# The scatters of the source order: 144 of them moved from ahead of the attention fetches to behind them

**Profile.** The page is one execution under the profiler, slowest core; times in us unless marked ns, Lnnn a source line. Parts: engine busy times, 40 slices in busy tenths (PEclk is TensorE's granted clock), DMA queues, the critical chain, the costliest instruction groups (busy, mean ns, idle before and its releaser), DMA issues.

```text
span 3062.2 us, 50372 instructions
## 1 busy us (share of the span) xinstructions
PE 2548.3 (83%) x11184; PEld 1406.8 (46%) x11185; DVE 1932.4 (63%) x5568; ACT 774.2 (25%) x2148; POOL 2050.7 (67%) x2080
## 2 busy tenths in 40 slices
PE   6789839999997978878678999999999968777771
PEld 2423215555555655555433444555555533333330
DVE  6089929999999877777773000355555555555557
ACT  0249814444443111111123333222222200000000
POOL 2048867777776777777777770577777767777771
PEclk7579969999998899899889999999999966777775
DMA  1010010000002333333443443567666643333333
GB/s 56 6 41 0 11 47 5 5 5 5 5 5 36 105 105 105 104 105 104 75 141 127 150 150 149 180 206 204 203 203 204 203 100 105 105 105 105 104 104 62
DMA packets 165839, 293.84 MB, mean 96 GB/s; under 512 B 55826, under 2 KB 74628, under 8 KB 165764
## 3 DMA queue, kind: packets, MB, share of 16 engines
q0 software_dynamic: 85760, 168.17, 23.6%
q1 hardware_dynamic: 80004, 124.76, 11.2%
HBM read 180.77 MB, written 112.00 MB: 96 GB/s over the span
## 4 chain that ended last, share of the span: by engine, by line
PE 37%; issue 19%; POOL 18%; DVE 12%; DMA 8%; DVEq 4%; ACT 1%; ACTq 0%; POOLq 0%
PE PS L506 36%; POOL WR L345 11%; POOL order_table L349 6%; DMA WR<-y_table,rows_of 4%; DMA WR<-h_table,idx 4%; DVE arena L921 2%; DVEq L242 2%; DVE M L929 2%; DVE X L750 1%; DVE WR L1016 1%; DVEq L929 1%; DVE n L1050 1%; PE PS L515 1%; DVE arena L747 0%; DVE ACC L987 0%
## 5 line engine op out<-in xcount | busy, mean ns | idle before, releaser
L506 PE MATMUL PS<-WR,arena 128*128 128x512 f32 (+2 forms) x3216 | 1193.4, 501 | 128.0 <-DVE WR L1016 93.1
L345 POOL DMA_INDIRECT WR<-y_table,rows_of x832 | 792.0, 952 | 372.2 <-issue 209.4
L506 PEld LDWEIGHTS PS<-WR,arena 128*128 128x128 f32 (+1 forms) x3216 | 516.6, 176 | 640.5 <-issue 295.8
L506 PE MATMUL PS<-WR 128*128 128x257 f32 (+2 forms) x1724 | 629.1, 476 | 142.1 <-DMA WR<-y_table,rows_of 90.3
L349 POOL DMA_INDIRECT order_table<-load,spot x392 | 437.8, 1117 | 301.4 <-DVEq L852 170.4
L1107 DVE TENSOR_TENSOR ACC<-ACC,PS 128x257 f32 x816 | 346.0, 424 | 447.2 <-PE PS L506 431.6
L506 PEld LDWEIGHTS PS<-WR 128*128 128x128 f32 (+2 forms) x1724 | 341.1, 219 | 471.7 <-DMA WR<-y_table,rows_of 323.0
L921 DVE TENSOR_REDUCE arena<-PS 128x8 f32<-128x1024 f32 x416 | 506.1, 1221 | 58.3 <-PE PS L506 58.3
L506 PE MATMUL PS<-arena 128*128 128x128 bf16 (+2 forms) x4260 | 473.9, 258 | 35.1 <-DVE arena L921 27.6
L345 POOL DMA_INDIRECT WR<-h_table,idx x416 | 410.8, 988 | 136.4 <-issue 104.6
L345 POOL DMA_INDIRECT arena<-s_table,idx x416 | 393.5, 946 | 137.3 <-issue 98.7
(11 more groups left out here) (167 smaller groups left out, 1716.6 us busy)
## 6 DMA issues: line engine op xcount, KB each, us to landing
y_table<-ACC SPq DMA_DIRECT2D x200, 256.0 KB, 2.0
y_table<-WR SPq DMA_DIRECT2D x200, 256.0 KB, 2.8
WR<-y_table,rows_of POOLq DMA_INDIRECT x832, 3.1
arena<-s_table,idx POOLq DMA_INDIRECT x416, 2.3
WR<-h_table,idx POOLq DMA_INDIRECT x416, 2.8
order_table<-load,spot POOLq DMA_INDIRECT x392
WR<-L_gnn_Wf SPq DMA_DIRECT2D x2, 2048.0 KB, 11.1
WR<-L_gnn_Wb SPq DMA_DIRECT2D x2, 2048.0 KB, 12.0
```

The costliest lines, as they stand in the source:

```text
L345: pool.indirect_dma_start(out=to, out_offset=None, in_=table, in_offset=bass.IndirectOffsetOnAxis(ap=column, axis=0)).then_inc(done, 16)
L506: return pe.matmul(*args, **kw)
```

**Starting point.**

| what | value |
|---|---|
| time, median of 3 runs | 3057.89 us (3057.09 to 3058.6) |
| the profiled execution's own time | 3064.16 us |
| span of the trace | 3062.2 us |
| granted TensorE clock, mean | 0.878 |
| TensorE busy | 2548.3 us, 83% |
| GpSimd (POOL) busy | 2050.7 us, 67%, 2080 instructions |
| VectorE (DVE) busy | 1932.4 us, 63% |
| ScalarE (ACT) busy | 774.2 us, 25% |
| chain that ended last | PE 37%, issue 19%, POOL 18%, DVE 12%, DMA 8% |

**Computes.**

```python
# layer 0 (attention); self loops are appended to src and dst
h = (x @ W).reshape(n, 8, 32)
e = leaky_relu(a_src[src] + a_dst[dst], 0.2)
m = segment_max(e, dst);  e = exp(e - m[dst])
alpha = e / (segment_sum(e, dst)[dst] + 1e-16)
out = segment_sum(h[src] * alpha[:, :, None], dst) + bias
x = layernorm(x + layernorm_affine(out))
# layer 1 (relations)
fwd = segment_sum((einsum('ni,rio->rno', x, Wf)[etypes, src] + bf) * norm_f, dst)   # by destination
bwd = segment_sum((einsum('ni,rio->rno', x, Wb)[etypes, dst] + bb) * norm_b, src)   # by source
x = layernorm(x + 2 * (x @ loop_weight) + self_bias + fwd + bwd)
```

**Patch.**

`BEFORE` is the number of scatters that GpSimd issues ahead of the fetches for the running maximum; the rest, from `BEFORE` to `C0` = 392, follow the last fetch of `h_table`. It goes from 144 to 0.

```diff
-BEFORE = 144
+BEFORE = 0
```

**After the run.** The kernel now needs 1.5% more time.

| | before | after |
|---|---|---|
| time, median of 4 runs | 3058.24 us (3057.09 to 3060.15) | 3104.78 us (3103.98 to 3106.97) |
| ratio | | 1.0153, 95% interval 1.0135 to 1.017 |
| the profiled execution's own time | 3064.16 us | 3105.09 us |
| span of the trace | 3062.2 us | 3103.1 us |
| granted TensorE clock, mean | 0.878 | 0.872 |

The kernel is 46.5 us slower by the medians and 40.9 us by the two profiled executions (3105.09 - 3064.16). The profiled execution of before was itself 5.9 us above its median, so the traces explain 41 of the 46.5 us. In a later session 13 executions of the kernel before took 3057.18 to 3064.36 us, with a median of 3062.37 us; experiments 1 to 4 are compared with these, experiment 5 with seven of its own session (median 3059.34 us).

What follows compares the result with a forecast made beforehand. GpSimd was taken to set the pace: 182 us of scatters behind, less 95.8 us slack and 46 us front gain, delay the y_table fetch 40 us; plus 1 us slow start gives 3099 us, 41 us slower, range 3089 to 3108.

Steps and rivals of the forecast that it cites:

- nothing is made up: After the first y_table fetch: between 1940 and 2480 TensorE is busy for 530.78 of 540 us, so must wait for late fetches.
- 40 us for the same delay: First y_table fetch: 1930.7 - 46 + (182 - 95.8) = 1971 us, 40 us later than before.
- some 85: Before the late y_table fetches: TensorE will have stood idle for some 85 us.
- The front gain: Before the running maximum: the attention fetch no longer waits for scatters; 46 us of 50.9, kept up to the scatters.
- The load as the cause of the 6.80 us: Front scatters: the first weights' load, issued at 378.73 us, held GpSimd up for 6.80 us before the scatter at 390.71.
- The cost of 182 us for 144 scatters: Behind the attention fetches: each scatter costs 0.96 us busy and 0.30 idle, 1.265 us; 144 take 182 us.
- The slack, said to keep its length: Before the first y_table fetch: GpSimd's 95.76 us stays, as stores and scatters both start 46 us earlier.
- The slow start of TensorE: TensorE's restart after standing idle before the y_table fetches: 1 us added.
- The sorting loop, whose speed-up was the strongest way to the other side: Sorting loop without scatters: a quarter off 186 us would be 46 us, giving 3053 us; faster by over 0.2%: 4%.

Runs made afterwards that it cites:

- experiments 1 to 4: Against the kernel before: 1: none in front, last 144 left out, 3035.59 us; 2: 144 more behind, 3155.58; 3: 88 in front, 3015.21; 4: 36 in front, 3060.7.
- experiment 5: Kernel before with no scatter in front, last 144 left out, each padding slot naming its own row: 3006.42 us, ratio 0.9827.

**Why the prediction was right.**

The forecast was 3099 us, 41 us slower, with a range from 3089 to 3108 us. The measured time is 3104.78 us, 46.5 us slower.

**The main cause.** The 144 scatters now stand in GpSimd's queue between the `h_table` fetches and the first `y_table` fetch, where GpSimd had only 95.76 us to spare. They take 188 us there. The first `y_table` fetch starts 41.4 us later (1972.06 against 1930.66 us), and TensorE stands idle for 97.10 us before it. That this is the cause, with no help from the front, is shown by the kernel before with 144 more scatters behind and its own 144 still in front: it was 93.2 us slower, and its first `y_table` fetch 91.4 us later.

**The sum, term by term.** From the traces, the block of scatters begins 51.0 us earlier (1507.92 to 1456.92), lasts 188.2 us longer (515.1 us for 392 against 327.0 us for 248) and uses up 95.8 us of slack: 188.2 - 51.0 - 95.8 = 41.4 us. From the first `y_table` fetch to the end of the span it is 1131.5 us before and 1131.0 after, so nothing is made up. The prediction had 182 - 46 - 95.8 = 40 us for the same delay. That it came so near the 41.4 us is in part luck: the scatters cost 6 us more than it said and the front gave 5 us more, and the two misses cancel. TensorE stood idle for 97.10 us, and not for some 85.

- *The front gain, said to be 46 us of 50.9.* The first fetch goes 49.9 us earlier, and the running maximum starts 46.1 us earlier (435.77 to 389.65 us). The first fetches now go beside the first weights' load and land after 5.8 to 6.3 us, where they took 2.3 to 2.5 us before. That is the 3.8 us that the start of the maxima lost. But the prediction took this lead to stay the same up to the scatters, and by the end of the `h_table` fetches it has grown to 51.0 us. Some 4 us of it come in the `h_table` fetches themselves: they last 542.6 us in the kernel after and 546.9 in the kernel before. In each of the other kernels that were run with no scatter in front they lasted 543.3 and 543.4 us, and with 36, 88 or 144 in front 546.3, 546.3 and 548.0 us. So this is hardly scatter from run to run; why it is so stays open.
- *The load as the cause of the 6.80 us.* The prediction estimated what the load would cost from a pause of 6.80 us that the load was said to cause among the scatters in front. That pause stands before the 114th scatter. Behind the `h_table` fetches too, in every kernel, the first pause of about 3 us stands before the 114th scatter in a row, and the next one before the 227th. So a pause comes there without the load; that the load made it longer is likely but not shown.
- *The cost of 182 us for 144 scatters.* It was 6 us more. The block of 392 has three of these pauses and the block of 248 before has two, and a pause of 3.0 us is 2.7 us above the usual 0.30. The first 248 scatters of the block also took 1.7 us longer than the 248 of before. A scatter behind them takes 1.274 us and not 1.265, 1.3 us more for 144.
- *The slack, said to keep its length.* This held. In the kernels that wait for the table's stores, the first `y_table` fetch goes 422.4 to 422.7 us after the first scatter behind, whether that starts at 1507.92 us or at 1457.50. What the scatters leave of it was 95.76 us for 248 before, 92.61 us for 248 with the front empty, where the block lasted 3 us longer, and 24.81 us for 304.
- *The slow start of TensorE, said to be 1 us.* It isn't there. After the hole the first four matmuls of 257 columns take 2.52 us, and before, after a wait of 5.07 us, they took 2.59; both then run at 1.03 us. The granted clock of the hole is 0.50, that is the level of 1.2 GHz. But the kernel before also restarted slowly: in the first 6.5 us of work the granted clock was 0.64 on average in both, and in the 10 us behind them 1.00 in both.
- *The sorting loop, whose speed-up was the strongest way to the other side.* With no scatter beside it VectorE is busy for 182.21 of 186 us and with them for 182.22, and the order is ready at 379.06 and at 379.02 us. The scatters had cost the loop nothing, so taking them away gave it nothing.

**What remains.** The sum of the traces gives 41 us, the medians 46.5 us. The difference is in the execution of before that was profiled, 5.9 us above its median; the 95% interval of the ratio begins at 41.3 us. In the later session 13 executions of the kernel before ranged over 7 us with a median of 3062.37 us, so the profiled one is not out of the ordinary. Against that median the kernel after is 42.4 us slower. Only one execution of before has a trace, so in which stage the faster ones save these us is not known.

**Both ends of the queue.** With 88 scatters in front and 304 behind, the kernel took 3015.21 us, 47.2 us less than before: in the kernel before, 109 scatters could be issued before the order was done, so 88 delay nothing, and 56 more behind fit the slack.

```profile
L349 POOL DMA_INDIRECT order_table<-load,spot x109: 957/1528/1534, 188.2 to 377.7; - x109
```

With 36 in front it took 3060.7 us, as much as the kernel before (ratio 0.9995), since 108 more behind overrun the slack by about what the front gives. By these waits the time should be flat while both blocks fit their gaps, though only the split at 88 was run there. Beyond either it goes up by some 1.2 to 1.4 us for each scatter: 47.2 us for the 35 too many in front, 44.1 us for the 36 between this kernel and the kernel after. The kernel before stood 35 scatters too far on one side (144 against 109), the kernel after some 69 on the other (392 behind against the 248 + 95.76 / 1.27 = 323 that fit).

**What to carry to other kernels.**

When work of an engine that issues in order is moved, count the gap that it leaves and the gap that it enters: the work is free up to the length of each, and costs in full beyond. Moving everything from a gap that was overfull by 51 us into one that had 96 us to spare overfilled that one by 92 us; a split by the two lengths won 47 us with the same lines. And where an experiment leaves work out, see what the rest then does with the data that are missing, as it may make another stage slower.

**What the runs showed of the hardware.**

- **A scatter beside VectorE's unbroken work on 16-bit floats (f16) takes longer, and VectorE doesn't notice.** In the sorting loop a scatter of GpSimd took 1.53 us, 1.83 us from one to the next, against mostly 0.96 and 1.27 us elsewhere. It did so from 206 us on. Within one scatter of the end of the f16 work at 371.4 us it was back at 0.96 to 1.16. In the first 16 us of the loop, where VectorE was busy for 3.84 and 3.86 of 4 us and not yet without a gap, most scatters took 0.96 to 1.17 us. ScalarE was as busy as VectorE, so that VectorE is the cause is not shown. VectorE was as busy with 106 scatters beside it as with none (182.22 and 182.21 us of 186). The Trainium skill, page "SBUF — State Buffer", section "Who interferes with whom", has it that a DMA issued from GpSimd can starve while VectorE holds the port pair that the two share, since GpSimd must write the descriptors. GpSimd's side of that agrees with the 1.53 us here. A scatter in front uses up 1.83 us of its gap and one behind only 1.27 us.
- **Fetches of one and the same row are slower than fetches of as many different rows.** With 144 scatters left out, a third of the slots (18,432 of 53,248) kept their padding, which named row 0 of the table. The 400 backward fetches then kept the DMA engines busy for 0.57 of 520 us at 100 GB/s. With a row of its own in each padding slot it was 0.36 of 500 us at 104 GB/s, and the kernel was 52.9 us faster than the kernel before instead of 26.8. The last fetches landed after 2.7 to 2.8 us; with row 0 as padding they took 7.2 to 7.6 us.
- **A pause in the issue of scatters comes at a fixed count.** GpSimd paused for about 3 us before the 114th and the 227th scatter of a block behind the `h_table` fetches, and before the 340th where the block was so long, in all seven kernels. No run shows the cause.
- **A long hole costs TensorE no more at the restart than a short one.** After 97.10 us of waiting its first group took 2.52 us, after 49.11 us 2.40, and after 5.07 us 2.59.
